# A preactivated 3x3 convolution on one core: a sixth pair of images computed with row products, and three output units added by VectorE alone

## The edit

Pairs 2, 4, 7, 9, 12 and 14 are computed with products, where it was 3, 6, 9, 12 and 14. The second away unit of pairs 3, 8 and 13, which ScalarE moved and GpSimd added, is added by VectorE straight from PSUM in two operations. The other edits follow from the two lists.

```diff
-WINOGRAD = (3, 6, 9, 12, 14)
+AWAY_BY_VECTOR = (3, 8, 13)
+WINOGRAD = (2, 4, 7, 9, 12, 14)
...
     def by_scalar(k, i):
-        return k != LAST and i == (0 if k in WINOGRAD else 1)
+        return k != LAST and k not in AWAY_BY_VECTOR and i == (0 if k in WINOGRAD else 1)
...
# GpSimd
             for k in range(NP):
-                if k >= 2 and k - 2 not in WINOGRAD and k != WINOGRAD[0]:
+                if k >= 2 and by_scalar(k - 2, 1) and k != WINOGRAD[0]:
                     add_away(k - 2, 1)
...
-                if k >= 2 and k - 2 not in WINOGRAD and k == WINOGRAD[0]:
+                if k >= 2 and by_scalar(k - 2, 1) and k == WINOGRAD[0]:
                     add_away(k - 2, 1)
...
# ScalarE
-                if k >= 2 and k - 2 not in WINOGRAD:
+                if k >= 2 and by_scalar(k - 2, 1):
                     move_away(k - 2, 1)
...
# VectorE
                 if k >= 1 and k - 1 not in WINOGRAD:
                     add_home(k - 1, 1)
+                    if k - 1 in AWAY_BY_VECTOR:
+                        add_away(k - 1, 1)
```

## The computation

```python
def _gn(v, G=32, eps=1e-05):
    g = v.reshape(B_, G, C_ // G, H_, W_)
    m = jnp.mean(g, axis=(2, 3, 4), keepdims=True)
    s = jnp.var(g, axis=(2, 3, 4), keepdims=True)
    return ((g - m) / jnp.sqrt(s + eps)).reshape(v.shape)

# bw = sign(W)
out = x + conv_general_dilated(_gn(x), bw, window_strides=(1, 1), padding=((1, 1), (1, 1)))
```

## Where the time went without the edit

| | before |
|---|---|
| median time | 200.17 us (199.96 to 200.38) |
| profiled execution, its time | 200.67 us |
| profiled execution, its span | 198.9 us |
| TensorE busy | 190.8 us, 96% |
| VectorE busy | 164.5 us, 83% |
| ScalarE busy | 149.7 us, 75% |
| GpSimd busy | 166.6 us, 84% |
| chain that ended last | PE 68%, ACT 14%, DVE 11%, DMA 3% |
| longest piece of that chain | PE L752, 135.6 us from 58.60 us |
| granted TensorE clock | 1.00 in every stretch |
| GpSimd's three operations on the lines of a pair (L366, L368, L370) | 1.27, 2.34, 1.26 us |
| ScalarE's std of the pair after (L425) released DVE L529 | 7.1 us of waits, 12 times |

### One profiled run, no edit

One profiled execution on the slowest core, in us unless ns is written; L12 is line 12 of the kernel. 1 busy time (PEld: TensorE's weight loads), 2 busy tenths in 40 slices (PEclk: granted clock), 3 DMA queues, 4 the chain that ended last, 5 costly groups with the idle time before them and its releaser, 6 DMA issues.

```text
span 198.9 us, 10035 instructions
## 1 busy us (share of the span) xinstructions
PE 190.8 (96%) x4482; PEld 168.3 (85%) x4482; DVE 164.5 (83%) x355; ACT 149.7 (75%) x142; POOL 166.6 (84%) x85
## 2 busy tenths in 40 slices
PE   1999999999999999999999999999999999999993
PEld 0578888879859998988999988899998999889992
DVE  2799999996999997689999768998877899816764
ACT  3185999799999179899909989981998999598000
POOL 1029786999999999999999997999999799999800
PEclk9999999999999999999999999999999999999999
DMA  6979887861789979898898886898696881826554
GB/s 212 363 230 289 286 284 240 300 222 53 298 249 341 302 275 281 292 329 286 288 341 314 277 330 194 291 304 310 246 300 270 282 330 44 330 86 240 222 196 161
DMA packets 18698, 52.17 MB, mean 262 GB/s; under 512 B 2080, under 2 KB 5024, under 8 KB 18656
## 3 DMA queue, kind: packets, MB, share of 16 engines
q1 hardware_dynamic: 18656, 51.54, 74.0%
HBM read 25.84 MB, written 25.69 MB: 259 GB/s over the span
## 4 chain that ended last, share of the span: by engine, by line
PE 68%; ACT 14%; DVE 11%; DMA 3%; issue 1%; SPq 0%; DVEq 0%; ACTq 0%
PE psum L752 68%; ACT halves L436 5%; DVE stats L512 5%; ACT xnorm L430 4%; DMA xbuf<-in_x_dram 3%; ACT moved L449 3%; DVE xbuf L583 1%; DVE xbuf L569 1%; DVE own L520 1%; ACT line_halves L459 1%; ACT std L425 1%; ACT lines_norm L463 1%; DVE xbuf L593 1%; DVE halves L551 1%; DVE dev L531 0%
## 5 line engine op out<-in xcount | busy, mean ns | idle before, releaser
L752 PE MATMUL psum<-halves,w_taps 64*64 64x385 f16 (+8 forms) x4140 | 183.2, 325 | 0.5 <-DVE halves L545 0.4
L752 PEld LDWEIGHTS psum<-halves,w_taps 64*64 64x64 f16 x4140 | 156.6, 107 | 19.2 <-ACT moved L449 1.0
L340 POOL TENSOR_TENSOR halves<-xnorm,halves 128x784 f16<-128x784 f32 (+5 forms) x35 | 91.6, 2635 | 19.7 <-ACT xnorm L430 19.5
L512 DVE BATCH_NORM_STATS2 stats<-xbuf 128x6 f32<-128x448 f32 x112 | 60.7, 612 | 4.1 <-DMA xbuf<-in_x_dram 4.0
L436 ACT ACTIVATE halves<-xbuf,coef 128x784 f16<-128x784 f32 (+5 forms) x35 | 50.7, 1449 | 2.4 <-DVE coef L535 1.8
L430 ACT ACTIVATE xnorm<-xbuf,coef 128x784 f32<-128x784 f32 (+5 forms) x35 | 50.5, 1443 | 0.0
L449 ACT ACTIVATE moved<-psum 64x784 f32<-64x784 f32 (+1 forms) x30 | 25.5, 850 | 8.3 <-PE psum L752 7.7
L355 POOL TENSOR_TENSOR xbuf<-xbuf,moved 128x784 f32<-128x784 f32 (+1 forms) x15 | 29.2, 1946 | 0.8 <-ACT moved L449 0.8
L583 DVE SCALAR_TENSOR_TENSOR xbuf<-psum,xbuf 64x784 f32<-64x784 f32 (+1 forms) x30 | 26.2, 874 | 0.9
L569 DVE SCALAR_TENSOR_TENSOR xbuf<-psum,xbuf 128x784 f32<-128x784 f32 x20 | 19.3, 966 | 4.8 <-PE psum L752 4.8
L381 POOL TENSOR_TENSOR line_halves<-lines_norm,line_halves 128x1512 f16<-128x1512 f32 (+1 forms) x10 | 20.9, 2107 | 0.5 <-ACT lines_norm L463 0.5
(11 more groups left out here) (36 smaller groups left out, 71.9 us busy)
## 6 DMA issues: line engine op xcount, KB each, us to landing
xbuf<-in_x_dram SPq DMA_DIRECT2D x48, 448.0 KB, 4.5
out_dram<-xbuf SPq DMA_DIRECT2D x43, 392.0 KB, 3.8
xbuf<-in_x_dram SPq DMA_DIRECT2D x16, 224.0 KB, 4.1
out_dram<-xbuf SPq DMA_DIRECT2D x5, 504.0 KB, 4.2
out_dram<-xbuf SPq DMA_DIRECT2D x5, 448.0 KB, 4.0
out_dram<-xbuf SPq DMA_DIRECT2D x5, 364.0 KB, 3.6
out_dram<-xbuf SPq DMA_DIRECT2D x5, 252.0 KB, 4.2
out_dram<-xbuf SPq DMA_DIRECT2D x1, 224.0 KB, 2.0
```

The lines of the kernel that those rows point to most:

```text
L340: nc.gpsimd.tensor_tensor(at(halves[:, k % HRING, 1, :], a, b), at(xnorm[:, k % NRING, :], a, b), at(halves[:, k % HRING, 0, :], a, b), AL ...
L512: nc.vector.bn_stats(stats[:, n, :], xbuf[:, s, n * STAT:(n + 1) * STAT]).then_inc(blocks_ready, 1)
L752: mm = pe.matmul(outs[:, :, left:right], weights, ins[:, :, left + dx:right + dx], start=first_step, stop=last_step)
```

## Measured

New time over old: 1.0185, so slower.

The kernel became slower: 204.4 us median against 200.75 us, a ratio of 1.0185 with a 95% interval of 1.0154 to 1.0216, so about 3.7 us. The prediction had 202.3 us and a range that ended at 204.2.

The account below looks back on a forecast made before the run. The prediction took TensorE to bound the kernel: 200.2 us, less 1.3 of matmuls, plus 3.7 of waits (2.4, 1.0 and 0.3), gave 202.6 us; slack in the schedule made it 202.3, range 199.6 to 204.2.

Parts of the forecast that it names:

- TensorE bounds the kernel, and a sixth product pair saves 1.26 us of matmuls: Whole matmul chain: 135.6 us of unbroken matmuls at its end; a product pair takes 10.5 us instead of 11.76.
- The busy times added: VectorE's list: some 8.4 us more on 164.5, about 2.6 for the new pair and 1.94 per away unit.
- When GpSimd is done with pair 4's lower halves: 63.6 us: GpSimd's queue, summed from 28.9 us, finishes pair 4's lower halves at 63.6 us.
- When TensorE wants them: 61.2 us: Pair 4: TensorE wants its lower halves at 61.2 us if not stalled by the late bank before.
- the forecast at pairs 2 to 4: Pairs 2 to 4: overlapping delays from VectorE's late bank and GpSimd's late lower halves, counted as 2.4 us.
- VectorE gives its bank back late, at 48.8 us, where TensorE wants it at 46.5: Pair 2: VectorE starts at 38.8 us instead of 37.2 and frees the bank after its inner products, at 48.8.
- The lateness of GpSimd and of VectorE overlap: Pairs 2 to 4: the late bank and the late lower halves overlap, together 2.4 us.
- 1.0 us at the end of pair 4, 0.3 around pair 9: Two further delays added to the 2.4 us: 1.0 us at pair 4's end and 0.3 around pair 9.
- The 0.3 us taken off the sum for slack: Whole kernel: some slack in the hand-made schedule makes 202.3 us likeliest, where the sum was 202.6.
- The strongest way to slower: Slower by over 2%: VectorE's lag returns at all three neighbours, 1.7 us each, giving 204.5 us; chance 0.12.

## Afterwards

### Why the prediction was wrong

The main cause of the slower time is the place of the first product pair. Pair 2 comes while GpSimd, ScalarE and VectorE have no lead on TensorE, and together with pair 4 it costs TensorE 4.0 us of waits up to the end of pair 4. With pair 2 computed by taps again, and all else of the change kept, the kernel took 201.9 us instead of 204.4, only 0.2 us were lost up to the end of pair 4, and the stretch from the first tap matmul to the last product matmul fell from 174.44 to 172.20 us, though TensorE then had 1.26 us more of matmuls. With pair 4 computed by taps instead, and pair 2 kept, it took 203.18 us (stretch 173.78), so the place counts and not only the number of product pairs. Whether a sixth product pair placed later would pay was not tried.

- *TensorE bounds the kernel, and a sixth product pair saves 1.26 us of matmuls.* Right. Without waits, two ordinary pairs and a product pair passed in 34.17 us and one of each in 22.35, which makes 11.82 and 10.53 us, 1.29 us apart.
- *The busy times added.* Right to 0.6 us: VectorE got 7.8 us more, where 8.4 were forecast.
- *When GpSimd is done with pair 4's lower halves: 63.6 us.* Right: they ended at 63.54 us. Adding up GpSimd's fixed list in order worked well here.
- *When TensorE wants them: 61.2 us.* This is the step that failed. It lies 3.0 us after the start of pair 4, which without waits is 46.5 + 11.76 = 58.2 us. I had taken the first nine steps of a home block and of an away block one behind the other, (392 + 448) x 9 columns, which at 504 columns in 0.21 us are about 3 us. But home and away blocks run in different quadrants at once, as the same prediction said of the pair's total, so the lower halves are wanted after 1.6 us: in the trace TensorE began pair 3 at 48.89, pair 4 therefore about 60.7, and stopped for its lower halves at 62.34. The Trainium skill says under TensorEngine Tiling (Array Packing), Key Properties, that tiles work independently and can load weights and multiply in parallel; the trace agrees, with a step of 504 columns in all four quadrants every 0.21 us. With 59.8 in place of 61.2, the forecast at pairs 2 to 4 would have been 3.8 us instead of 2.4. Measured were 4.0 us: pair 4's last product matmul started 60.31 us after the first tap matmul, and without waits that would have been 56.33, the 45.80 us at which the kernel before had its first product pair, also after three ordinary ones, and 10.53 for one more. The same slip would have hidden the first wait, 0.8 us for pair 2's own lower halves: GpSimd was done with them at 38.2 us, and TensorE stopped for them at 37.4, 1.6 us into the pair; 3.0 us into it would have been 38.8.
- *VectorE gives its bank back late, at 48.8 us, where TensorE wants it at 46.5.* Right in kind: its inner product adds ended at 48.2 us, and TensorE, itself 1.3 us late by then, had wanted the bank at 47.6. ScalarE's move out of an away bank, which ended 0.6 us later, was not in the forecast.
- *The lateness of GpSimd and of VectorE overlap.* Right, and the runs show how closely. With about 5 us taken from GpSimd's list ahead of pair 4, pair 4 ended 1.5 us earlier, but TensorE then waited 0.7 us for VectorE's product adds; with VectorE's three extra units taken off as well, no wait was left after 48.14 us, and the stretch was 171.76 us, though this was the fastest of four executions (201.81 us, with a median of 202.86).
- *1.0 us at the end of pair 4, 0.3 around pair 9.* Mis-sized both ways: behind pair 4 no wait, in pairs 10 to 12 1.1 us. The latter is VectorE's work: with its three extra away units given back to ScalarE and GpSimd it was gone, and the kernel took 203.56 us, the stretch 1.07 us shorter. Three such units (of pairs 4, 8 and 13) added by VectorE in the kernel before cost 0.98 us of its stretch.

The sum by parts: 1.3 us less of matmuls, 4.0 us of waits at pairs 2 to 4, 1.1 us of waits in pairs 10 to 12, less 0.3 us that the kernel before lost in pairs 4 to 6 (34.46 us, where the same mix took 34.17 later): 3.5 us on the stretch, and 3.7 us in the medians. With 1.4 us more for the one term the forecast of 202.3 us would have been 203.7, and a range moved up by as much would have held the time. Most of the 0.7 us that are then left is no fault of the working: it started from 200.2 us, and the kernel before took 200.75 us beside the kernel after. The 0.3 us taken off the sum for slack rested on no row.

The strongest way to slower, as I saw it, was a lag of VectorE of 1.7 us at each of the three neighbours, 204.5 us in all. The time came close to that, but not by that way: VectorE's extra adds cost about 1.1 us of the stretch altogether, all of it in pairs 10 to 12.

### What to carry to other kernels

To see whether a cheaper kind of work on the bounding engine pays, lay out the feeding engines' fixed lists from the first item, and set each end against the moment the bounding engine wants it; for two streams that run side by side in the array, that moment is found by the longer of them, not by their sum. Averages would have passed this change (GpSimd 83%, VectorE 85% busy), and so they hide a start where nobody has a lead. That suggests putting costly pairs where the feeders have one; no run here tried six product pairs without pair 2. When one wait is taken away, look at once for the next queue that is nearly as late, and relieve both before the experiment is judged.

### What had not been expected

Three engines were late within about a microsecond of one another at pairs 2 to 4: TensorE stood 1.25 us for GpSimd, 0.49 for VectorE and 0.23 more for ScalarE. Moving one operation of 1.85 us forward in ScalarE's list, to free a bank for TensorE sooner, put 2.39 us of idle time into VectorE, and a run that shortened the lists of GpSimd and VectorE besides it came out at 204.05 us, no better than the 203.18 us with GpSimd's list alone shortened. Apart from that, the time outside the stretch varies between executions of nearly the same program: the first tap matmul started at 11.3 to 12.5 us, and the last store of 224 KB took 2.0 to 3.7 us, which is as much as most of the differences sought here.
